# A decoder layer on eight cores: broadcasts with 96 rows, step sizes in another bank, one more drive on GpSimd

### What is the reference?

```python
proj = hidden_states @ W_in.T
x, gate = (proj[..., :D_IN], proj[..., D_IN:])
...
x = silu(xc)                       # after a convolution over 4 steps
ssm = x @ W_x.T
ts, Bm, Cm = (ssm[..., :R], ssm[..., R:R + N], ssm[..., R + N:])
ts, Bm, Cm = rms_forward(ts), rms_forward(Bm), rms_forward(Cm)
dt = softplus(ts @ W_dt.T + b_dt)
A = -exp(A_log)
def step(state, inp):
    dt_t, B_t, C_t, u_t = inp
    state = state * exp(dt_t[..., None] * A) + (dt_t * u_t)[..., None] * B_t[:, None, :]
    return state, einsum('bdn,bn->bd', state, C_t)
...
y = (ys + x * D) * silu(gate)
return y @ W_out.T
```

### Which lines change?

Four things change. The broadcasts contract over all 96 rows of `bc` (64 of them zeroed at the start) rather than over its last 32, and three of the gate's products are put between the first two. The step sizes of tiles 2 and 3 (part 1) go to the bank `y`, so that gate tile 4 no longer waits for them, and the sums over the states do. GpSimd makes the drive of unit 1, from its own copy of `u`, ahead of its first product with C. GpSimd's first input waits for VectorE's.

```diff
-BY_POOL = sorted(POOL_DRIVES.values())
+BY_POOL = sorted([1, *POOL_DRIVES.values()])
...
-        DT_BANK = (M[0], M[0], M[1], M[0], M[1])
+        DT_BANK = (M[0], YB, M[1], M[0], M[1])
...
             def drive(q):
                 at = q // UPS
-                if q < UPS:
+                if q == 1:
+                    pool.wait_ge(b1_copied, 1)
+                elif q < UPS:
                     pool.wait_ge(bc_in[q - 1], 16)
                 pool.wait_ge(pool_input, at + 1)
-                pool.wait_ge(scan_done, q - DRIVES + 1)
+                if q >= DRIVES:
+                    pool.wait_ge(scan_done, q - DRIVES + 1)
+                b_n = b1[:, :, :].unsqueeze(2).to_broadcast([P, NU, ST, L]) if q == 1 else by_state(q, 0)
                 pool.tensor_tensor(shaped(q, drv[:, q % DRIVES, :, :]), by_tile(q, u_pool[:, at % 2, :, :]),
-                                   by_state(q, 0), ALU.mult).then_inc(pool_drive, 1)
+                                   b_n, ALU.mult).then_inc(pool_drive, 1)
 
+            pool.wait_ge(u_ready, 1)
             pool_inputs(0)
+            drive(1)
...
             def gate_tile(t, ks=range(NK)):
...
-                        pe.wait_ge(dt_ready, g + 1)
+                        pe.wait_ge(dt_ready, g + 1 if g > 1 else 1)
...
             def dt_tiles(p):
                 if p == 1:
-                    pe.wait_ge(dt_ready, 1)
+                    pe.wait_ge(bc_copied, 2)
...
             def broadcast(s, first, o):
...
-                    last = pe.matmul(o[:, n * L:(n + 1) * L], lhsT=ident[R:SSM, row:row + 1].to_broadcast([2 * NS, P]),
-                                     rhs=bc[R:SSM, :], start=True, stop=True)
+                    last = pe.matmul(o[:, n * L:(n + 1) * L], lhsT=ident[0:SSM, row:row + 1].to_broadcast([SSM, P]),
+                                     rhs=bc[:, :], start=True, stop=True)
...
             def sum_states(q):
                 if q == 0:
-                    pe.wait_ge(bc_copied, 2)
+                    pe.wait_ge(dt_ready, 2)
...
             pe.wait_ge(bc_ready, 1)
+            pe.wait_ge(ones_ready, 3)
             broadcast(0, 0, YB).then_inc(bc_full, 1)
+            gate_tile(1, range(3, 6))
             broadcast(0, NU, DA[1]).then_inc(b1_full, 1)
-            gate_tile(1, range(3, 8))
+            gate_tile(1, range(6, 8))
...
+            dve.memset(bc[0:R, :], 0.0).then_inc(ones_ready, 1)
...
             def drive(q):
...
-                elif q == 1:
-                    dve.wait_ge(b1_copied, 1)
                 elif q < UPS:
                     dve.wait_ge(bc_in[q - 1], 16)
...
-                b_n = b1[:, :, :].unsqueeze(2).to_broadcast([P, NU, ST, L]) if q == 1 else by_state(q, 0)
-                dve.tensor_tensor(shaped(q, drv[:, q % DRIVES, :, :]), by_tile(q, u[:, i0:i0 + ST, :]), b_n,
+                dve.tensor_tensor(shaped(q, drv[:, q % DRIVES, :, :]), by_tile(q, u[:, i0:i0 + ST, :]), by_state(q, 0),
                                   ALU.mult).then_inc(drive_done, 1)
```

### What does the profiler show before the change?

One profiled execution on the slowest core, in us unless ns is written; L12 is line 12 of the kernel. 1 busy time (PEld: TensorE's weight loads), 2 busy tenths in 40 slices (PEclk: granted clock), 3 DMA queues, 4 the chain that ended last, 5 costly groups with the idle time before them and its releaser, 6 DMA issues.

```text
span 180.0 us, 3115 instructions; the slowest of 8 cores (173.7 to 180.0 us)
## 1 busy us (share of the span) xinstructions
PE 160.8 (89%) x1102; PEld 133.8 (74%) x1102; DVE 130.0 (72%) x180; ACT 115.2 (64%) x367; POOL 98.4 (55%) x67
## 2 busy tenths in 40 slices
PE   6679999999995699999798988998989799899982
PEld 6669999999995699989688874755647466356771
DVE  0333464644297997999999999999999993335663
ACT  2043533244499938999999999999999750122140
POOL 1000022022014599978989969999799999900000
PEclk9988999999999669999999999999999999999998
DMA  4999999998008999999999895874000000000003
GB/s 91 269 321 321 340 333 338 294 245 329 24 2 257 286 336 411 327 276 209 197 222 213 245 347 213 298 261 179 0 23 21 0 4 0 0 0 0 0 4 102
DMA packets 9691, 33.03 MB, mean 183 GB/s; under 512 B 1444, under 2 KB 1924, under 8 KB 9483
## 3 DMA queue, kind: packets, MB, share of 16 engines
q1 hardware_dynamic: 9292, 32.50, 59.0%
q10 hardware_dynamic: 384, 0.33, 0.9%
HBM read 32.36 MB, written 0.47 MB: 182 GB/s over the span
## 4 chain that ended last, share of the span: by engine, by line
PE 39%; ACT 18%; DVE 13%; POOL 12%; DMA 10%; issue 6%; SPq 0%; DVEq 0%; POOLq 0%; ACTq 0%
PE decay L565 17%; ACT decay L460 13%; POOL h L368 8%; DVE h L867 6%; PE shared L644 5%; DMA rows<-x 4%; DMA bc_all<-bc_rows 4%; POOL drv L355 3%; PE y L548 3%; PE shared L565 3%; PE decay L731 3%; DVE drv L855 3%; DMA bc_rows<-bc 2%; PE decay L548 2%; PE y L576 2%
## 5 line engine op out<-in xcount | busy, mean ns | idle before, releaser
L460 ACT ACTIVATE decay<-dt,a_neg 128x111 f32<-128x111 f32 x256 | 73.0, 340 | 1.0 <-DVE h L867 0.9
L368 POOL TENSOR_TENSOR h<-h,bc_all 128x896 f32<-128x896 f32 x31 | 64.2, 2090 | 6.5 <-DVE h L867 6.3
L867 DVE TENSOR_TENSOR_SCAN h<-decay,drv 128x896 f32<-128x896 f32 x31 | 62.1, 2012 | 1.9 <-ACT decay L460 1.7
L565 PE MATMUL shared<-xnT,wr 128*128 128x112 f32 x256 | 32.9, 285 | 3.8 <-DVE dt L820 3.8
L565 PEld LDWEIGHTS shared<-xnT,wr 128*128 128x128 f32 x256 | 31.3, 200 | 4.4 <-DVE dt L820 4.2
L644 PE MATMUL shared<-wr,v 128*112 128x512 f32 x64 | 29.9, 595 | 2.0 <-DVE sg L831 1.3
L548 PE MATMUL y<-ident,h 128*112 128x128 f32 x240 | 30.8, 280 | 0.0
L548 PEld LDWEIGHTS y<-ident,h 128*112 128x112 f32 x240 | 27.9, 138 | 3.6 <-issue 2.5
L565 PE MATMUL decay<-xnT,wr 128*128 128x112 f32 x256 | 30.4, 284 | 0.0
L565 PEld LDWEIGHTS decay<-xnT,wr 128*128 128x128 f32 x256 | 30.3, 201 | 0.0
L796 DVE SCALAR_TENSOR_TENSOR xs<-decay,cst,xs 128x111 f32<-128x111 f32 (+2 forms) x48 | 15.9, 331 | 14.9 <-ACT xs L408 13.7
(11 more groups left out here) (131 smaller groups left out, 141.1 us busy)
## 6 DMA issues: line engine op xcount, KB each, us to landing
wr<-w_in SPq DMA_DIRECT2D x32, 512.0 KB, 13.5
wr<-w_out SPq DMA_DIRECT2D x16, 512.0 KB, 15.4
kv<-ctx SPq DMA_DIRECT2D x1, 1500.0 KB
kT<-ctx_t SPq DMA_DIRECT2D x1, 1500.0 KB, 32.7
bc_all<-bc_rows SPq DMA_DIRECT2D x3, 448.0 KB, 6.4
wx<-w_x SPq DMA_DIRECT2D x1, 768.0 KB, 15.9
wdt<-w_dt SPq DMA_DIRECT2D x1, 520.0 KB
rows<-x SPq DMA_DIRECT2D x2, 224.0 KB, 6.4
```

Of the source, the lines that this page charges most:

```text
L368: pool.tensor_tensor(hc, hc, by_state(q, 1), ALU.mult).then_inc(hc_done, 1)
L460: ins = act.activation(decay[q % DECAYS][:, r, 1:L], dt[:, tile, 1:L], ACT.Exp, scale=a_neg[:, tile, n:n + 1])
L565: last = pe.matmul(o, lhsT=w[:, k * P:(k + 1) * P], rhs=xnT[:, k, :], start=(k == 0), stop=(k == NK - 1))
L867: dve.tensor_tensor_scan(states, D[q % DECAYS][:, 0:RUNS * L], drv[:, q % DRIVES, :, :].rearrange("p r t -> p (r t)"), 0.0, ALU.mult, ALU. ...
```

### How fast was the old version?

| | us |
|---|---|
| time, median of three runs | 180.33 (179.49 to 182.4) |
| the profiled execution: its time | 182.06 |
| the same: span of the slowest core (core 1) | 180.0 |
| spans of the eight cores | 173.7 to 180.0 |
| PE busy | 160.8 |
| DVE busy | 130.0 |
| ACT busy | 115.2 |
| POOL busy | 98.4 |

### What was expected?

From 48 to 68 us the slowest core was taken as bound by the DMAs returning B and C and work behind them, then by nearly full ScalarE, VectorE, GpSimd. Terms summed near zero (-0.4 to +1.5 us): 180.2 us, range 178.0 to 182.0.

### Did it help?

Change in run time: +1.4%.

The kernel became slower: 183.81 us (median of four runs, 181.93 to 187.35) against 180.23 us (four runs of the kernel before), a ratio of 1.0145 with a 95% interval of 1.0089 to 1.02. That is some 2.6 us (0.0145 x 180.23), more than the measurement is uncertain, and less than 2%. Some executions of any kernel are in a slower state, which ratios here leave out and medians don't; the profiled execution of the changed kernel, 187.35 us, is one, so what follows is counted from an event inside the stage and not from its start.

The account below looks back on a forecast made before the run.

Parts of the forecast that it names:

- The moved drive buys nothing: Unit 1's drive (1.06 us) leaves VectorE, but its scan needs ScalarE's decays and the next drive its DMA: about nothing gained.
- 96 rows and reordered gate work cost nothing: Broadcasts over 96 rows and reordered gate products on TensorE: priced at zero, since no row showed idle time there.
- Gate tile 4 runs some 3.5 us earlier: On TensorE, gate tile 4 had waited 3.49 us for step sizes; its own bank removes that wait.
- the 0.3 us that were predicted: ScalarE's start on the step sizes of tiles 4 to 7: at best 0.3 us earlier.
- TensorE's idle time only shifts behind the sum of unit 0: TensorE's idle time moves behind the sums of unit 0, as GpSimd's second product, ending near 65.6 us, is not moved.
- the strongest way to slower: TensorE, idle from about 61.4 to 65.6 us, loses its clock; eight step-size matmuls take 1.9 us, ScalarE starts later.
- the new wait was forecast at 4.2 us: TensorE's idle stretch before the sum of unit 1, forecast from about 61.4 to 65.6 us.
- The size of that way: If TensorE's clock falls, ScalarE starts 1 to 1.5 us later and the time is about 182 us.

### Why was the prediction wrong?

**The main cause.** With the step sizes of tiles 2 and 3 in their own bank, gate tile 4 (a projection that nobody waits for there) runs early and no longer stands between TensorE's waits and its sum over the states of unit 1. TensorE idles ahead of the sums of units 0 and 1, its granted clock falls from 1.00 to 0.50 (on five cores in the wait right ahead of the sum of unit 1, on two cores earlier), and the step sizes of tiles 4 to 7 are made at 1.2 GHz on seven of eight cores: 1.89 us where they took 1.04. ScalarE waits for them, VectorE for ScalarE, and all is full from there on, so the delay lasts. The bank move alone gave 1.3% (183.22 us against 180.9), with it undone and the rest of the change kept 0.1% remained, and with the gap filled by wide matmuls, so that the clock stayed at 1.00 on all eight cores, the changed kernel took 0.9974 of the time before (interval 0.9931 to 1.0016). That it is the clock and not the order rests on this run.

- *The moved drive buys nothing.* Right. With unit 1's drive on GpSimd its scan came 2.65 us after unit 0's instead of 3.10, and VectorE then waited for the DMA. With all of the change but the bank move the ratio was 1.0012 (0.9969 to 1.0054).
- *96 rows and reordered gate work cost nothing.* Right, by the same run; the three broadcasts took 1.06 us each, where they had taken 1.14, 1.05 and 1.14.
- *Gate tile 4 runs some 3.5 us earlier, but ScalarE's wait for the step sizes of tiles 4 to 7 hangs on the sum of unit 1 and so on GpSimd's second product, which the change doesn't move.* Right. With the clock kept, ScalarE got the step sizes 2.07 us after that product, against 2.46 before: the 0.3 us that were predicted measured 0.4.
- *TensorE's idle time only shifts behind the sum of unit 0, and so the time stays at 180.2 us.* This step failed. Here the fall of the clock shifted with the idle time, from a place where nobody waits for TensorE (gate tile 4) to one where ScalarE does. The prediction named this only as the strongest way to slower, at 1 to 1.5 us on ScalarE and a time of 182; it is what happened on seven of eight cores, and the trace of before gave reason to expect it: there 3.49 us of idle time had been followed by a clock of 0.50, and the new wait was forecast at 4.2 us.
- *The size of that way, a time of about 182 us and at most 1.5 us in the sum.* Too small. On ScalarE it was 1.3 us (3.75 against 2.46 us after GpSimd's second product), as forecast. But only the eight step-size products had been priced. The clock stayed at 0.50 through gate tile 5 as well (3.30 us, against 1.94 at full clock), behind which stands the last of the sums that ScalarE copies next, so unit 6's scan waited 1.24 us for its decays where it had waited 0.43. To that scan the delay is 2.1 us, and to the end 2.2 us, by the medians of the cores with a late DMA (121.7 against 119.5 us from GpSimd's drive of unit 3). The measured ratio says 2.6 us, from 1.6 to 3.6.

Not all cores pay. On a core whose DMA of B and C had landed early, VectorE's own chain is later than the step sizes: with the change core 4 made them in 1.89 us and needed 120.5 us from GpSimd's drive of unit 3 to the end, core 7 made them in 1.04 us and needed 120.3. The time is that of the slowest core, and the slowest had the late DMA.

The Trainium skill, "TensorE: Matmul & The Clock Gate", section "HAM oscillation — how this bites in real kernels", describes a kernel whose short pieces of matmul work each start at the low clock after a wait for a DMA, and advises to keep the work in one piece. The traces here agree on the fall after a wait (4.13 us idle on core 2 with the change, then 0.50), and add that filler between two waits is worth something even when its result isn't urgent.

### What carries over to other kernels?

Before moving work that "only waits" out of an idle stretch of TensorE, ask what runs first after the stretch that will be left, and whether another engine waits for it: here the fall of the clock was paid by what came next. Work that nobody waits for is better placed between the wait and the urgent matmuls (with gate tile 4 put between the two sums, and no work added, the changed kernel took 181.61 us against 181.96 before), and the price of a fallen clock has to include everything on TensorE until the clock is back, not the next group alone. When the clock is suspected, fill the gap with dense matmuls and look at the granted clock first: only if it stayed up does the time answer the question.

### What did the runs show of the hardware?

- The clock also fell behind a stretch in which the engine was busy. On core 3 of the run with 14 matmuls of 64 columns in the gap TensorE was busy at them for 3.24 us and idle for only 0.73 us, and then the clock fell to 0.50; behind the same matmuls it fell on two more cores, which idled 1.07 and 1.86 us, and not on the other five. With five matmuls of 336 columns there, 2.99 us, it stayed at 1.00 on all eight cores, though core 4 idled 1.44 us behind them.
- Work without a gap did not bring the clock back at once: with the change it was at 0.50 on core 5 from 64 to 76 us, though TensorE worked without a gap from 68.58 us on, first at sums and step sizes and then at gate tile 5.
